# Expert stage of an adaLN block: the order of two VectorE operations, each unit's product and the weighing of the next unit's gate

## The diff under test

In VectorE's program, the call that makes the product of unit p (`hidden_of`) is placed before the call that weighs the gate of unit p+1 (`weigh_gate`), in all three places where they stand together. At the end of a tile the same holds for the product of the last unit and the weighing of the next tile's first gate. Nothing else differs.

```diff
@@ tile_body of VectorE
                 for p in range(LAG + 1, UNITS):
                     if is_first(t):
                         low_weights(p)
+                    hidden_of(t, p, (u + p) % 2)
                     if p + 1 < PAIRS:
                         weigh_gate(t, p + 1, (u + p + 1) % 2)
                     elif more and p == PAIRS:
                         weigh_gate(t + 1, 0, r1)
-                    hidden_of(t, p, (u + p) % 2)
                     if p == LAG + 1 and u == 0:
                         gate_of(b)
                     if ahead:
@@
                 if more:
                     for p in range(LAG + 1):
+                        hidden_of(t + 1, p, (r1 + p) % 2)
                         weigh_gate(t + 1, p + 1, (r1 + p + 1) % 2)
-                        hidden_of(t + 1, p, (r1 + p) % 2)
                 add_out(t)
 
             dve.wait_ge(x_first, 16)
@@
                 low_weights(p)
                 if p == 0:
                     weigh_gate(0, 0, 0)
+                hidden_of(0, p, p % 2)
                 weigh_gate(0, p + 1, (p + 1) % 2)
-                hidden_of(0, p, p % 2)
             tile_body(0, 0, True, True)
```

## What the kernel has to compute

```python
logits = jnp.dot(x, Wr) + br
aff = jax.nn.sigmoid(logits)
top_v, top_i = jax.lax.top_k(aff, K)                      # K = 8 of E = 32
top_w = top_v / (jnp.sum(top_v, axis=-1, keepdims=True) + 1e-09)
w_full = jnp.zeros((T, e_total)).at[jnp.arange(T)[:, None], top_i].set(top_w)
shared = jnp.dot(silu(jnp.dot(x, Wg_s) + bg_s) * (jnp.dot(x, Wu_s) + bu_s), Wd_s) + bd_s
gate = silu(jnp.einsum('th,ehi->eti', x, Wg) + bg[:, None, :])
up = jnp.einsum('th,ehi->eti', x, Wu) + bu[:, None, :]
down = jnp.einsum('eti,eih->eth', gate * up, Wd) + bd[:, None, :]
routed = jnp.einsum('te,eth->th', w_full, down)
return shared + routed
```

## Where the time went without the edit

| | before |
|---|---|
| time, median of 3 runs | 1181.04 us (1179.67 to 1183.47) |
| profiled execution, own time | 1179.14 us |
| span of the trace | 1177.3 us |
| granted TensorE clock, mean | 0.991 |
| PE busy over the span | 1065.8 us (91%) |
| DVE busy over the span | 791.6 us (67%) |
| ACT busy over the span | 648.4 us (55%) |
| POOL busy over the span | 536.0 us (46%) |

### Profiler output for the unedited kernel

How to read it: one execution, slowest core, us unless ns; L and a number is a source line. 1 busy time by engine, 2 the same in 40 slices (tenths; PEclk the granted TensorE clock), 3 DMA queues, 4 the chain that set the end, 5 groups by cost and what they waited for, 6 DMA issues and landing times.

```text
span 1177.3 us, 20853 instructions
## 1 busy us (share of the span) xinstructions
PE 1065.8 (91%) x5684; PEld 827.6 (70%) x5684; DVE 791.6 (67%) x1798; ACT 648.4 (55%) x1336; POOL 536.0 (46%) x604
## 2 busy tenths in 40 slices
PE   5999999999999999999999999878788878878887
PEld 3778777787877787787878777655556656555554
DVE  5777777677776777777677777655465565555453
ACT  2565665566665566665466666454544454454443
POOL 4444444445443444443544443245354444544544
PEclk9999999999999999999999999999999999999999
DMA  8000000000000000000000000244260715526060
GB/s 261 2 0 0 0 1 1 1 0 0 0 0 0 0 0 0 0 0 0 0 1 0 0 0 1 52 95 98 56 143 15 152 39 115 110 44 145 22 143 9
DMA packets 30373, 44.29 MB, mean 38 GB/s; under 512 B 3168, under 2 KB 12928, under 8 KB 29952
## 3 DMA queue, kind: packets, MB, share of 16 engines
q1 hardware_dynamic: 30336, 43.86, 16.5%
HBM read 41.23 MB, written 2.62 MB: 37 GB/s over the span
## 4 chain that ended last, share of the span: by engine, by line
PE 53%; DVE 15%; issue 13%; ACT 10%; DMA 6%; POOL 2%; ACTq 1%; SPq 1%; DVEq 1%; POOLq 0%
PE mixed L336 15%; PE turned L1207 10%; DVE probs L881 7%; PE scores L1196 6%; PE scores L1193 6%; ACT scores L1105 5%; PE scores L1197 5%; PE project L336 5%; DMA kT_hl<-w_rows 4%; DVE nmax L587 3%; PE scores L336 3%; PE turned L336 2%; PE scores L1195 1%; ACT probs L976 1%; DMA w_rows<-wq 1%
## 5 line engine op out<-in xcount | busy, mean ns | idle before, releaser
L336 PE MATMUL mixed<-pT_hl,v_hl 128*128 128x512 f32 (+3 forms) x1152 | 288.5, 367 | 0.9 <-DVE pT_hl L605 0.9
L984 ACT ACTIVATE pT_hl<-turned 128x512 fp32r<-128x512 f32 (+3 forms) x384 | 187.1, 489 | 167.7 <-PE turned L1207 167.7
L520 POOL TENSOR_TENSOR pT_hl<-probs,pT_hl 128x512 fp32r<-128x512 f32 x136 | 175.4, 1290 | 212.9 <-ACT pT_hl L1083 212.7
L449 POOL TENSOR_SCALAR probs<-probs,rtotal 128x512 f32<-128x512 f32 (+6 forms) x224 | 164.5, 738 | 186.7 <-DVE rtotal L592 186.7
L605 DVE TENSOR_TENSOR pT_hl<-turned,pT_hl 128x512 fp32r<-128x512 f32 (+3 forms) x384 | 209.3, 552 | 46.2 <-ACT pT_hl L984 40.5
L587 DVE TENSOR_REDUCE nmax<-scores 128x1 f32<-128x512 f32 (+7 forms) x256 | 192.5, 753 | 68.8 <-PE scores L1197 68.6
L976 ACT ACTIVATE probs<-scores,nmax 128x512 f32<-128x512 f32 (+7 forms) x256 | 189.3, 740 | 81.8 <-DVE nmax L587 81.8
L1083 ACT ACTIVATE pT_hl<-probs 128x512 fp32r<-128x512 f32 x136 | 86.0, 632 | 202.5 <-DVE probs L881 202.5
L1207 PE MATMUL turned<-eye,probs 128*128 128x128 f32 x1152 | 189.1, 278 | 6.2 <-DVE probs L598 2.0
L336 PEld LDWEIGHTS mixed<-pT_hl,v_hl 128*128 128x128 f32 x1152 | 178.5, 190 | 22.4 <-DVE pT_hl L605 9.2
L336 PE MATMUL scores<-hT_hl,arena 128*128 128x512 f32 x408 | 132.3, 433 | 56.2 <-DVE probs L881 56.1
(11 more groups left out here) (137 smaller groups left out, 1359.1 us busy)
## 6 DMA issues: line engine op xcount, KB each, us to landing
kT_hl<-w_rows SPq DMA_DIRECT2D x16, 512.0 KB, 5.9
qT_hl<-w_rows SPq DMA_DIRECT2D x16, 512.0 KB, 9.6
wo_hl<-w_rows SPq DMA_DIRECT2D x16, 512.0 KB, 13.4
arena<-w_rows SPq DMA_DIRECT2D x16, 512.0 KB, 16.6
x<-in_L_attn_x_dram SPq DMA_DIRECT2D x4, 512.0 KB, 7.4
out_dram<-x SPq DMA_DIRECT2D x8, 256.0 KB, 2.3
w<-in_L_ffn_Wg_dram SPq DMA_DIRECT2D x1, 1024.0 KB, 7.2
w<-in_L_ffn_Wu_dram SPq DMA_DIRECT2D x1, 1024.0 KB, 7.5
```

The source lines that it names most:

```text
L336: mm = pe.matmul(to, left[a], right[c], start=first and n == 0, stop=last and n == 2)
L449: pool.tensor_scalar(probs[:, at], probs[:, at], rtotal[:, i:i + 1], 1.0, ALU.mult, ALU.mult)\
L520: pool.tensor_tensor(act_hl[:, LO, z, :], hf[:, r, :], f32(act_hl[:, HI, z, :]), ALU.subtract)\
L984: act.activation(pT_hl[:, HI, s % RING, at], turned[s % 2][:, at], ACT.Copy).then_inc(p_high, 1)
```

## Expected

A two-engine ring closing once per unit (2.68 us) was the bound, TensorE afterwards: 17 x 2.07 = 35.2, plus 3.6 and 3, gives 41.8 us per tile; 7.5 x 7.4 = 55 us saved. Predicted 1126 us, 1108 to 1150.

## Timing with the edit

New time over old: 0.932, so faster.

| | before | after |
|---|---|---|
| time, median | 1180.66 us (1179.67 to 1183.47, 4 runs) | 1100.77 us (1099.54 to 1103.92, 4 runs) |
| span of the profiled execution | 1177.3 us | 1102.1 us |
| granted clock, mean | 0.991 | 0.993 |

The ratio is 0.932 (95% interval 0.930 to 0.935): 79.9 us faster by the medians, 75.2 us by the two traces (the profiled execution of after was the slowest of its four). 55 us were forecast. The direction and the mechanism of the gain came out; its size lies outside the stated range.

A forecast was written before the change was run, and what follows sets the result against it.

The forecast's parts named there:

- the mechanism of the gain: Expert stage: a VectorE and ScalarE ring closing once per 2.68 us unit would span two units, 1.34 us each.
- the stated range: Whole kernel: 1108 to 1150 us around a predicted 1126 us; faster was given 0.93.
- the pace: Units of the expert stage: TensorE sets it after the change, 3 x 0.69 = 2.07 us per unit instead of 2.68.
- a tile after the change: Expert stage, 17 units: 35.2 us of matmuls, 3.6 of other work and about 3 of waits, 41.8 us.
- the 3.6 us of other work: Per tile of the expert stage: what 49.2 us leaves beyond 17 x 2.68 = 45.6, expected unchanged.
- about 3 us of exposed waits: At each tile's start: the weights' DMA path doesn't shorten while units beside it do, partly hidden in TensorE's lead.
- half a saving for the first: First of eight tiles: counted at half of 7.4 us because it splits weights too, giving 7.5 tiles.
- The strongest way to the other side: Product delays next weighing, awaiting up matmuls or GpSimd's split; 0.4 us more over 136 units, 1235 us; slower 0.04.

## Review

### Why the prediction missed: the mechanism right, the saving per tile too small

**The cause of the gain.** Before, four operations on two engines followed each other once per unit: VectorE weighed the gate of unit p+1, then made the product of p; ScalarE rounded that product, and only behind that, in its own program order, came the SiLU of unit p+2, which released the next weighing. The chain of waits of the kernel before shows it without gaps, one turn in 2.68 us (start us, us, what):

```profile
1001.33 0.65 ACT scores L1105
1002.01 0.04 DVE probs L868
...
1002.62 0.75 DVE probs L881
...
1003.47 0.05 ACT pT_hl L1083
...
1004.01 0.65 ACT scores L1105
```

With the product first, the chain SiLU, weighing, product, rounding belongs to one unit, and ScalarE puts the next unit's SiLU in between; it closes once in two units. That is the main cause of the gain: units come 2.09 us apart instead of 2.68. In the chain of the changed kernel, in the steady part, only TensorE is left:

```profile
1069.92 0.47 PE mixed L336 x2
1070.39 0.70 PE turned L336 x3
1071.09 0.69 PE scores L336 x3
1071.79 0.69 PE mixed L336 x3
```

Three runs show that this is the cause and not only a reading: an extra ScalarE operation inside the chain added 61 us in the old order (1180.9 to 1242.3) and 7 us in the new one (1100.8 to 1108.0). And with VectorE's order untouched but ScalarE's SiLU moved ahead of the rounding, the time fell to 1144.4 us.

**Right: the pace.** The prediction took 2.07 us per unit from TensorE's triples of matmuls 0.69 us apart. The changed kernel runs at 2.09 where nothing else comes in. Beside the 2.68 before, that saves 0.59 us per unit, or 10.0 us in a tile of 17 units.

**Right by luck: a tile after the change.** 41.8 us was forecast: the matmuls of 17 units, the 3.6 us of other work that the prediction read in a tile before, and 3 us of new waits. From the first tile's start to the last tile's start the mean is (1059.90 - 767.83) / 7 = 41.7 us. Two errors cancel in it. The other work was read from one pair of tile starts, 49.2 us apart, and that was a tile without routing; the mean before is (1123.69 - 765.12) / 7 = 51.2 us, so the other work was 5.6 us and not 3.6. And the new waits were far below 3 us. The first error does not touch the saving: other work that is the same before and after drops out of the difference.

**The step that failed: "about 3 us of exposed waits" in every tile, and half a saving for the first.** The prediction's saving of 7.4 us per tile was 17 x 0.61 = 10.4 us from the pace, less 3 us of waits that the weights' DMA at a tile's start would newly expose; and it counted 7.5 tiles. Measured, the eight tiles saved 77.9 us, and the pace alone, at 0.59 us per unit, gives 80.2. So the new waits come to 2.3 us net over all eight tiles, not to 3 us in each. By kind of tile:

- The two plain tiles, which prepare a further tile but route no batch, saved 8.0 us each, so they have 2.0 us of new waits, nearest to the forecast.
- The three tiles that route the next batch saved 10.0 each, the whole of the pace. Something else got cheaper in them: ScalarE's two table loads around the sigmoid. In the old order they stood inside the closed chain: the weighing beside them came at 1051.83, after one at 1046.00, 5.83 us instead of 2.68. With the sigmoid replaced by SiLU, so that no table is loaded, those tiles fell by 3.2 us each in the old order and by 1.2 to 1.8 in the new one. So, by one trace of each kernel, opening the chain hid 1.4 to 2.0 us of the loads, about as much as the new waits.
- The last two tiles, which prepare no further tile, saved 10.8 and 11.4, more than the pace gives.
- The first tile was given half the saving because it also splits the weights; it saved 9.6.

Against the forecast of 55.5 us, the first tile adds 3.7 and the missing waits 21.7 (8 x 3 less 2.3); the pace of 2.09 instead of 2.07 takes off 2.7, and the stage that began later in the trace of the changed kernel another 2.7. That gives the 75.2 us of the traces but for rounding.

The table loads of the tiles that route read like this in ScalarE's timeline, before and then after:

```profile
1048.11 1.28 ACT L1097 ACT_TABLE_LOAD   x1
1049.41 0.42 ACT L1097 ACTIVATE peT<-peT 128x256 f32<-128x256 f32 x1
1049.84 1.28 ACT L1105 ACT_TABLE_LOAD   x1
1051.14 0.66 ACT L1105 ACTIVATE scores<-turned,b 128x512 f32<-128x512 f32 x1
```

```profile
999.27 1.28 ACT L1097 ACT_TABLE_LOAD   x1
1000.57 0.42 ACT L1097 ACTIVATE peT<-peT 128x256 f32<-128x256 f32 x1
1001.00 1.28 ACT L1105 ACT_TABLE_LOAD   x1
1002.30 0.66 ACT L1105 ACTIVATE scores<-turned,b 128x512 f32<-128x512 f32 x1
```

The operations are the same; what differs is TensorE beside them. Before, its next up projection started at 1053.23 after 3.48 us of idle time; in the changed kernel it is busy for all of the stretch from 1000 to 1004 us and waits 0.38 us later. The Trainium skill, "ScalarE: Activation LUTs", section "What ACT_TABLE_LOAD costs", gives about 1283 ns for a load and adds a drain of about 1380 ns to every switch. The 1.28 us agree with this trace; a drain of that length doesn't show, as the load starts 0.02 us after the operation ahead of it and the next operation 0.02 us behind it.

**Why the waits stayed away: the tile's end.** The forecast had the weights' DMA as a cost that grows, and on VectorE it did, by 0.6 us per tile (us in total, times, longest; before, then after):

```profile
DVE probs L868 <- DMA kT_hl<-w_rows: 19.0, 8, 3.8
```

```profile
DVE probs L868 <- DMA kT_hl<-w_rows: 23.8, 8, 3.6
```

It did not see that the swap also takes the last product of a tile out from behind that wait. TensorE's next up projection needs the buffer that this product frees, so the wait on VectorE no longer reaches TensorE in full: its longest wait for a product is 1.0 us in the changed kernel. With the old order kept at the end of a tile alone the kernel took 1123.3 us, 22.6 more than the changed one, or 17.8 more inside the stage by the traces, and TensorE waited 2.1 to 3.2 us for the product at each of the seven tile starts behind such an end. Over seven tile ends that is 2.5 to 3.2 us each, the size that the forecast gave. Its 3 us fit a kernel whose last product still stands behind the DMA, and not this one. Of the 79.9 us, 22.6 thus hang on the tile ends; the other 57 came even with the old order there, from the units inside the tiles.

**The strongest way to the other side** was a ring through TensorE, with a product that is now held up. It didn't come: TensorE's waits for the product are 6.9 us in the changed kernel. Such a ring exists in the old order instead, beneath the one that bound it: with ScalarE's order opened and VectorE's kept, units came 2.30 us apart and not 2.10. The swap on VectorE opens both at once.

What stays open: what the 2.0 us of new waits in the plain tiles consist of, why the last two tiles saved more than the pace gives, and what the splitting of the weights costs the first tile in either order; no run isolated them. How much of the loss at the tile ends is idle time and how much lower clock is estimated only: in the run with the old order there, four tile starts show the lower clock, and those tiles lost about 2.2 us more each than the other three.

### What to carry to other kernels

Where no engine is full, follow the chain of waits around one period and count over how many units it closes; an in-order engine whose queue mixes "late step of the old unit" and "early step of the new one" can close it once per unit, and swapping two calls can double the number of units that it spans, at no work. Measure the period of the outer loop over all its turns, not over one pair: here one pair was 2 us short of the mean. Before adding a new wait to the sum, look at what the new order lets run ahead of it: here the last product of each tile moved in front of the DMA wait, and most of the 3 us per tile were not paid. An extra on an engine of a closed chain is paid nearly in full (here 0.51 us per unit for an operation that takes 0.54 us of ScalarE's time), and opening the chain can give a part of such extras back, as it did with the table loads.

### What the hardware showed beyond the expected

A wait of TensorE can cost more than its length. Before, after the 3.48 us of idle time beside the table loads, three matmuls took 1.65 us rather than 0.97, and the granted clock was 0.57 from 1053 to 1057 us, against 1.00 on both sides:

```profile
1049.00:1053.00 4.00, 0.76 (x4) 0.27 (x2) 1.17 (x2) 2.76 (x4) 0.52 (x1) 1.00 0.00 0
1053.00:1057.00 4.00, 3.77 (x10) 3.00 (x11) 2.28 (x11) 1.81 (x3) 1.55 (x2) 0.57 0.02 6
1057.00:1062.00 5.00, 4.51 (x20) 3.02 (x18) 4.18 (x22) 1.84 (x3) 3.57 (x3) 1.00 0.00 0
```

The mean of 0.991 over the span hides this: over the tiles that load the tables it was 0.97, and 1.00 in the same tiles when no table was loaded. The Trainium skill, "TensorE: Matmul & The Clock Gate", section "HAM oscillation — how this bites in real kernels", describes a kernel whose waits for data send TensorE back to its lower clock again and again. These traces agree in kind: the lower clock followed the wait of 3.48 us here, and, in the kernel with the old order at the tile ends, four of the seven waits of 2.06 to 3.17 us at the tile starts. The other three, of 2.06, 2.12 and 2.17 us, were not followed by it, though one of the four was shorter than two of them (2.09 us).
